# Gating and scattering the second mixture of experts inside the attention loop

**Profiler page.** How to read it: one execution, slowest core, us unless ns; L and a number is a source line. 1 busy time by engine, 2 the same in 40 slices (tenths; PEclk the granted TensorE clock), 3 DMA queues, 4 the chain that set the end, 5 groups by cost and what they waited for, 6 DMA issues and landing times.

```text
span 1693.4 us, 32793 instructions
## 1 busy us (share of the span) xinstructions
PE 1408.9 (83%) x9938; PEld 1068.6 (63%) x9938; DVE 1020.2 (60%) x2877; ACT 889.8 (53%) x1563; POOL 529.8 (31%) x923
## 2 busy tenths in 40 slices
PE   5999998499925789999999999999999873349991
PEld 4788786399913456666666666666666543339990
DVE  4666787222254457787777778777777755502224
ACT  4665665255513446666666667666666550115550
POOL 2443165455512222222112222211220004735551
PEclk9999999599965789999999999999999985569995
DMA  8500011377732210111110111110010000147774
GB/s 286 212 1 1 0 36 38 106 230 224 228 112 63 69 47 17 42 46 46 46 46 16 30 46 46 46 46 24 22 46 17 17 1 27 53 126 223 225 217 151
DMA packets 94847, 138.81 MB, mean 82 GB/s; under 512 B 13955, under 2 KB 71819, under 8 KB 92706
## 3 DMA queue, kind: packets, MB, share of 16 engines
q1 hardware_dynamic: 84050, 120.27, 22.7%
q0 software_dynamic: 9088, 16.88, 2.9%
q10 hardware_dynamic: 1616, 0.53, 0.1%
HBM read 88.66 MB, written 50.79 MB: 82 GB/s over the span
## 4 chain that ended last, share of the span: by engine, by line
PE 50%; DVE 6%; ACT 5%; issue 4%; POOL 4%; DMA 3%; SPq 0%; ACTq 0%; POOLq 0%; DVEq 0%
PE banks L1259 12%; PE banks L1244 11%; PE banks L1219 11%; PE banks L747 4%; PE banks L757 4%; POOL sorted L679 3%; ACT work L1354 3%; PE banks L1266 2%; PE banks L1225 2%; DVE x L947 2%; PE banks L1284 1%; DVE m_rec L1480 1%; DMA shared<-mixed 1%; DVE m_own L1480 1%; ACT q_rec L1349 1%
## 5 line engine op out<-in xcount | busy, mean ns | idle before, releaser
L1354 ACT ACTIVATE work<-banks 128x1024 f32<-128x1024 f32 x384 | 377.7, 1024 | 99.5 <-PE banks L1244 98.7
L1480 DVE TENSOR_REDUCE m_rec<-banks 128x2 fp32r<-128x512 f32 x512 | 334.7, 683 | 75.7 <-PE banks L1219 74.7
L1449 POOL TENSOR_SCALAR parts<-shared,headmask 96x256 fp32r<-96x256 f32 x256 | 117.5, 475 | 464.9 <-PE banks L1225 319.7
L790 ACT ACTIVATE work<-banks,work 128x256 f32<-128x256 f32 x312 | 147.7, 473 | 207.2 <-PE banks L747 207.2
L1219 PE MATMUL banks<-wide,q_rec 96*128 96x512 f32 x512 | 229.1, 456 | 5.1 <-DVE m_rec L1480 4.6
L686 POOL DMA_INDIRECT mixed<-shared,row_index x156 | 153.3, 983 | 169.8 <-DVE shared L922 140.9
L1480 DVE TENSOR_REDUCE m_own<-banks 128x2 fp32r<-128x512 f32 x256 | 169.8, 685 | 48.8 <-PE banks L1219 47.8
L757 PEld LDWEIGHTS banks<-work 128*128 128x128 f32 x1248 | 187.7, 192 | 15.9
L747 PE MATMUL banks<-xn,work 128*128 128x256 f32 x624 | 189.4, 389 | 0.0
L757 PE MATMUL banks<-work 128*128 128x128 f32 x1248 | 188.6, 275 | 0.0
L1244 PE MATMUL banks<-q_rec,wide 128*128 128x256 f32 x1024 | 176.4, 295 | 10.6 <-ACT q_rec L1349 7.0
(11 more groups left out here) (262 smaller groups left out, 2277.2 us busy)
## 6 DMA issues: line engine op xcount, KB each, us to landing
work<-in_experts SPq DMA_DIRECT2D x78, 578.0 KB, 4.1
sorted<-shared SPq DMA_DIRECT2D x16, 1032.0 KB, 17.0
xb<-sorted SPq DMA_DIRECT2D x78, 129.0 KB
shared<-mixed SPq DMA_DIRECT2D x16, 512.0 KB, 3.9
shared<-draft_k SPq DMA_DIRECT2D x48, 128.0 KB, 2.6
shared<-draft_q SPq DMA_DIRECT2D x48, 128.0 KB, 2.6
shared<-draft_rq SPq DMA_DIRECT2D x48, 128.0 KB, 2.6
draft_k<-splits SPq DMA_DIRECT2D x16, 256.0 KB, 2.0
```

The lines of the kernel that those rows point to most:

```text
L790: nc.scalar.activation(b.h[:, n % 2, m, :], bank[:, m, 0:SLOTS], ACT.Gelu, bias=b.wb[:, n % DEPTH, 1024 + m:1025 + m]).then_inc(s["z_gelu" ...
L1354: nc.scalar.activation(b.p[:, k.slot("unit", P_SLOTS), :].rearrange("p (a n) -> p a n", a=2), bank[:, st:st + 2, :], ACT.Exp, scale=SCALE) ...
L1449: ins = nc.gpsimd.tensor_scalar(b.k_own[0:QK, 4 * g + h, :], b.k_parts[:, g, 0:SEQ], b.headmask[0:QK, h:h + 1], 1.0, ALU.mult, ALU.mult)
L1480: nc.vector.reduce_max(cols[:, t, at:at + 2 * step:step], src.rearrange("p (a n) -> p a n", a=2), AX.X).then_inc(s["s_free"], 1)
```

**Timings so far.**

- median of three runs: 1691.31 us
- the profiled execution, its time and its span: 1695.25 us, 1693.4 us
- TensorE busy, share of the span: 1408.9 us, 83%
- VectorE, ScalarE, GpSimd busy: 1020.2, 889.8, 529.8 us
- scatters of the second mixture (line 679): 64, median 958 ns each
- GpSimd, 128x4 power (line 448): 1038 ns
- GpSimd, 128x512 sum (line 483): 1273 ns
- VectorE, 128x512 maximum (line 1480): 683 ns
- TensorE busy in 1480 to 1500 us: 0.00 of 20 us, granted clock 0.50

**Reference program.**

```python
x = x + 0.5 * L0_ffn(norm(x)); x = x + L0_attn(norm(x)); x = x + 0.5 * L0_ffn(norm(x))
x = x + 0.5 * L1_ffn(norm(x))     # mixture of experts, first
x = x + L1_attn(norm(x))          # attention with a recursive pass over two past states and a gate
x = x + 0.5 * L1_ffn(norm(x))     # mixture of experts, second
# L1_ffn, for every row:
logits = xf @ Wr + br                       # 8 experts
topw, sel = top_k(logits, 2); topw = softmax(topw)
h = gelu(xf @ W1[e] + b1[e]); y = h @ W2[e] + b2[e]   # for the two chosen experts
out = sum over the two of topw * y
```

**Modification.** After the second tile of an entry's sum, VectorE also aggregates its statistics; GpSimd computes the inverse deviation, the centred rows and the doubled, normed rows; TensorE transposes them and computes logits, VectorE picks experts and keeps a running count, TensorE and VectorE make ranks and slots, and GpSimd issues four scatters. These events are put into the step order; the twelve looped steps carry them once each. The gate behind attention and its semaphores are gone. The rows of an entry lie in the buffer that the expert blocks load into later. The transposed rows are copied by VectorE here, where ScalarE did it before.

```diff
@@ def step_order
+        yield from (("route", kind, 0, 0, 0) for kind in ("stat", "turn", "logits", "rank", "send", "sent"))
...
-        side[1, last_at] += [("fin", "mix", 1, 0, 0)]
+        side[1, last_at] += [("fin", "mix", 1, 0, 0), ("route", "stat", 0, 0, 0)]
+        side[2, last_at] += [("route", "turn", 0, 0, 0)]
+        side[3, 0] += [("route", "logits", 0, 0, 0)]
+        side[3, min(3, last_at)] += [("route", "rank", 0, 0, 0), ("route", "send", 0, 0, 0)]
...
+    if fin:
+        yield "route", "sent", 0, 0, 0
@@ def att_tensor
+        elif what == "route" and kind == "turn":
+            pe.wait_ge(s["t_rows"], ENTRY_ROWS * k.at("fin") + ENTRY_ROWS)
+            for j in range(BT):
+                mm = pe.transpose(out_s[:, tiles[j]], b.entry_rows[:, j, 0, 0:C], b.ident[:, :])
+            mm.then_inc(s["s_full"], 1)
+            k.mark["route"] = k.at("s")
+        elif what == "route" and kind == "logits":
+            pe.wait_ge(s["s_free"], k.mark["route"] + 1 + S_SLOTS)
+            for j in range(BT):
+                mm = pe.matmul(out_s[:, NE * j:NE * j + NE], b.entry_xT[:, tiles[j]], b.wr[:, :], start=True, stop=True)
+            mm.then_inc(s["s_full"], 1)
+        elif what == "route" and kind == "rank":
+            pe.wait_ge(s["t_hot"], k.at("fin") + 1)
+            pe.matmul(out_s[:, 0:BT * NE], b.lower[:, :], b.taken[:, 0, 0:BT, :].rearrange("p j e -> p (j e)"),
+                      start=True, stop=False)
+            pe.matmul(out_s[:, 0:BT * NE], b.every[:, :], b.running[:, 0:BT, :].rearrange("p j e -> p (j e)"),
+                      start=False, stop=True).then_inc(s["s_full"], 1)
@@ def att_gpsimd
+        if kind == "stat":
...
+            nc.gpsimd.tensor_tensor(r, whole, b.half_power[:, 0:BT], ALU.pow).then_inc(done, 1)
...
+            nc.gpsimd.tensor_tensor(b.entry_rows[:, :, :, 0:C], b.centred[:, :, None, :].to_broadcast(each),
+                                    r[:, :, None, None].to_broadcast(each), ALU.mult).then_inc(s["t_rows"], 1)
...
+        elif kind == "send":
+            pool.wait_ge(s["t_slot"], entry + 1)
+            pool.sem_inc(s["t_going"], 1)
+            for j in range(BT):
+                for n in range(2):
+                    nc.gpsimd.indirect_dma_start(
+                        b.sorted[:, :], bass.IndirectOffsetOnAxis(ap=b.slot[:, j, n:n + 1], axis=0),
+                        b.entry_rows[:, j, n, :], None).then_inc(s["t_sent"], 16)
+        elif kind == "sent":
+            pool.wait_ge(s["t_sent"], ENTRY_SENT * entry + ENTRY_SENT)
+            pool.sem_inc(s["t_clear"], 1)
@@ def att_vector
+            v.wait_ge(s["t_bn"], BT * k.at("fin") + g + 1)
...
+            nc.vector.bn_aggr(b.mv[:, g, :], b.bn[:, g, :]).then_inc(s["t_mv"], 1)
+        elif what == "route" and kind == "turn":
+            v.wait_ge(s["s_full"], k.at("s") + 1)
+            nc.vector.tensor_copy(b.entry_xT[:, :], src[:, 0:SEQ]).then_inc(s["s_free"], 1)
...
@@ def moe_gpsimd, moe_tensor, moe_scalar, moe_vector: everything under "gate" is taken out
-    for c in range(NCH if gate else 0):
-        pool.wait_ge(*s.at("xn_ready", c + 1))
-        pool.wait_ge(*s.at("slot", c + 1))
-        for j in range(CT):
-            for k in range(2):
-                nc.gpsimd.indirect_dma_start(
...
```

More of the change, by code:

```diff
@@ L93 @@
 STATS_SEMS = ["stats", "var", "sd"]
-MOE_SEMS = ["xn_ready", "xt_full", "xt_ready", "lg_full", "lg_ready", "picked", "hot", "counted", "rank_full",
-            "rank", "rank_read", "slot", "rows_0", "rows_1", "rows_2", "rows_3", "total", "table", "listed", "x_0", "x_1", "x_2", "x_3",
+MOE_SEMS = ["xn_ready", "picked", "hot", "counted",
+            "rank", "slot", "rows_0", "rows_1", "rows_2", "rows_3", "total", "table", "listed", "x_0", "x_1", "x_2", "x_3",
             "w_0", "w_1", "w_2", "w_3",
@@ L103 @@
             "x_added", "rt", "rt_diff", "rt_exp"]
-MOE_XT, MOE_LG, MOE_RANK, MOE_TOTAL = (6, 5), 7, 4, 3
+MOE_TOTAL = 3
 BLK_XT, BLK_Y = 4, (5, 6)
@@ L116 @@
 PICKS = 2 * CT + 1
-MOE_COUNTS = {"xn_ready": NCH, "xt_full": NCH, "xt_ready": NCH, "lg_full": NCH, "lg_ready": NCH,
-              "picked": PICKS * NCH, "hot": 2 * NCH, "counted": TILES + 1, "rank_full": NCH, "rank": 2 * NCH,
-              "rank_read": NCH, "slot": NCH, "rows_0": 256, "rows_1": 256, "rows_2": 256, "rows_3": 256, "total": 1,
+MOE_COUNTS = {"xn_ready": NCH, "picked": PICKS * NCH, "hot": 2 * NCH, "counted": TILES + 1, "rank": 2 * NCH,
+              "slot": NCH, "rows_0": 256, "rows_1": 256, "rows_2": 256, "rows_3": 256, "total": 1,
               "table": 19, "listed": 3, "x_0": 160, "x_1": 160, "x_2": 160, "x_3": 144,
@@ L124, with __init__ @@
               "rt": 4, "rt_diff": NCH, "rt_exp": 1}
-GATE_COUNTS = ("xt_full", "xt_ready", "lg_full", "lg_ready", "rank_full", "rank_read")
 class Turn:
-    def __init__(self, sems, stats, turn):
-        self.sems, self.stats, self.turn = sems, stats, turn
+    def __init__(self, sems, turn, routed):
+        self.sems, self.turn, self.routed = sems, turn, routed
     def __getitem__(self, name):
@@ L137, in at @@
     def at(self, name, count):
-        before = 0 if name in GATE_COUNTS else MOE_COUNTS[name]
-        return self.sems[name], count + self.turn * before
+        return self.sems[name], count + self.turn * MOE_COUNTS[name]
 A_AT = tuple(range(NCH))
@@ L647, in moe_sync @@
     sp.wait_ge(*s.at("listed", 3))
-    for slot in range(RING):
-        sp.wait_ge(*s.at(f"rows_{slot}", 16 * 2 * CT * NCH // RING))
+    if s.turn == 0:
+        for slot in range(RING):
+            sp.wait_ge(s[f"rows_{slot}"], 16 * 2 * CT * NCH // RING)
+    else:
+        sp.wait_ge(s.routed["t_sent"], ENTRY_SENT * BATCH)
     for n in range(NBLK):
@@ L669, in moe_sync, with moe_gpsimd @@
         sp.dma_start(b.yl[:, c % 2, :, :], back[c]).then_inc(s[f"back_{c % 2}"], 16)
-def moe_gpsimd(pool, nc, b, s, gate):
-    for c in range(NCH if gate else 0):
-        pool.wait_ge(*s.at("xn_ready", c + 1))
-        pool.wait_ge(*s.at("slot", c + 1))
-        for j in range(CT):
-            for k in range(2):
-                nc.gpsimd.indirect_dma_start(
-                    b.sorted[:, :], bass.IndirectOffsetOnAxis(ap=b.slot[:, c * CT + j, k:k + 1], axis=0),
-                    b.xrow[:, c % RING, j, k, :], None).then_inc(s[f"rows_{c % RING}"], 16)
+def moe_gpsimd(pool, nc, b, s):
     for n in range(NBLK):
@@ L689, in moe_gpsimd, with moe_tensor @@
                 oob_is_err=False).then_inc(s[f"sent_{n % DEPTH}"], 16)
-def moe_tensor(pe, nc, b, s, gate):
+def moe_tensor(pe, nc, b, s):
     bank = b.banks
[L695 to L731, removed]
+    if s.turn == 0:
+        counts = b.before[:, TILES, :]
+    else:
+        pe.wait_ge(s.routed["t_hot"], BATCH)
+        counts = b.running[:, BT, :]
+    pe.matmul(bank[:, MOE_TOTAL, 0:NE], b.every[:, :], counts, start=True, stop=True).then_inc(s["total"], 1)
     def turn_block(n):
@@ L771, in moe_tensor, with moe_scalar @@
                 turn_block(n + 2)
-def moe_scalar(act, nc, b, s, layer, gate):
+def moe_scalar(act, nc, b, s):
     bank = b.banks
[L776 to L783, removed]
+    if s.turn == 0:
+        act.wait_ge(s["rt_diff"], NCH)
+    else:
+        act.wait_ge(s.routed["t_diff"], BATCH)
     nc.scalar.activation(b.rt[:, 1, :], b.rt[:, 0, :], ACT.Exp).then_inc(s["rt_exp"], 1)
@@ L797, in moe_scalar, with moe_vector @@
             gelu(n, m)
-def moe_vector(v, nc, b, s, layer, stats, gate):
+def moe_vector(v, nc, b, s, stats):
     bank = b.banks
[L803 to L816, removed]
     def table():
@@ L883, in weigh @@
         nc.vector.tensor_tensor(w2, w1, ex, ALU.mult).then_inc(steps, 1)
[L885 to L901, removed]
     table()
@@ L965 @@
                          "placed_q", "placed_rq", "pv_done", "pv_saved", "inv", "summed", "half_bg", "kept",
-                         "kept_older", "mix", "x_added"]
+                         "kept_older", "mix", "x_added", "t_zero", "t_bn", "t_bn_read", "t_mv", "t_stat", "t_centred", "t_rows", "t_pick",
+                         "t_diff", "t_hot", "t_slot", "t_going", "t_sent", "t_clear"]
 S_BANKS, ST_BANK, PV_BANK = (0, 1, 7), 2, 6
@@ L972 @@
 P_SLOTS = 6
+ENTRY_STATS, ENTRY_ROWS, ENTRY_PICKS, ENTRY_SENT = 7, 2, 11, 16 * 2 * BT
 def maxima(kind, g):
@@ L1120, in count_event @@
         pass
+    elif what == "route":
+        k.add("s", int(kind in ("turn", "logits", "rank")))
     elif kind in ("k", "q", "rq"):
@@ L1192, in body @@
     def body(what, kind, g, u, t, e):
-        uses_s = what in ("max", "flip") or what != "place" and kind in ("k", "q", "rq")
+        uses_s = (what in ("max", "flip") or what == "route" and kind in ("turn", "logits", "rank")
+                  or what != "place" and kind in ("k", "q", "rq"))
         uses_st = what in ("turn", "unit", "prep", "own", "mid", "past", "fin") and not uses_s
@@ L1329, in body @@
     def body(what, kind, g, u, t, e):
```

(139 more changed lines are left out.)

**Outcome.** The kernel now needs 1.6% less time.

The changed kernel takes 1662.78 us, the median of four runs (1661.15 to 1668.59), against 1691.96 us for the kernel before in the same session. The ratio is 0.9835, with a 95% interval of 0.9809 to 0.986. The profiled execution took 1668.59 us, with a span of 1666.8 us; it is the slowest of the four.

What follows compares the result with a forecast made beforehand. Where the change acts, GpSimd's one-by-one scatters were taken as the bound, and TensorE in the attention loop. 1691 less 82 from the tail plus 35 (15 entries at 2.3) gave 1644 us; predicted 1645, range 1618 to 1672.

Steps and rivals of the forecast that it cites:

- A tail of about 30 us instead of 112: Between attention's last row and the experts' first wide matmul: only the last entry's own chain stays, a gain of 82 us.
- Statistics and rows: In the tail, the last entry's variance and rows on GpSimd were to take about 6 us.
- the road from the last landing to the first wide matmul: In the tail, the stretch after the last scatter lands was to stay at 9.5 us.
- The new matmuls cost TensorE 1.3 us an entry: In the attention loop, logits, two transposes and ranks add some 1.3 us an entry to TensorE, in full on the path.
- The forecast of 0.45 us for four: In the loop, an entry's four logit matmuls take about 0.45 us at full clock; eight took 1.72 at half clock.
- GpSimd has room in the loop: In the attention loop, GpSimd has room for the added routing; the sum gave it no cost.
- TensorE is held up by 1 us an entry: In the loop, VectorE gets about 4 us more; TensorE, at most three banks ahead, waits an estimated 1 us an entry.
- The strongest way to the other side: In the loop, VectorE's blocked queue stalls TensorE about 6 us an entry, 7 with late copies; 1714 us; slower given 0.06.

**Why the prediction was nearly right, and which of its terms was not.**

The kernel became 29 us faster, 1662.78 us against 1691.96, because the gate and the scatters of the second mixture left the tail. Between the last sum of attention and the experts' first wide matmul passed 112.4 us before and 26.9 us after, a gain of 85.5 us. The attention loop gave 54.6 us of it back. Forecast were 1645 us with a range of 1618 to 1672; the time lies inside the range, 18 us above its likeliest value.

- A tail of about 30 us instead of 112, a gain of 82: held. It was 26.9 us. Statistics and rows took 5.0 us instead of 6, and the road from the last landing to the first wide matmul 7.8 us instead of 9.5.
- The new matmuls cost TensorE 1.3 us an entry, in full on the path: right in kind, too small. Two transposes, four logit matmuls and four for the ranks show 1.81 us a step (4.3, 6.1, 4.0 and 3.7 us in ten steps, each group's own busy time; the groups overlap a little). The logits' four take 0.61 us at full clock, 0.15 each; the old eight took 1.72 us at half clock, 0.215 each. The forecast of 0.45 us for four took the time of a matmul as halved with the doubled clock; it fell by less than a third.
- GpSimd has room in the loop, so its part was put at nothing: this is the step that failed. It had room in sum (10.9 us busy of a 50.3 us step before, 18.7 of 54.6 after), but not at that place. Its queue stands 13.1 us until the slots are made and then issues scatters for 5 us, and the key and query copies behind them, which had run ahead before, come together and late, while VectorE works on SBUF tiles. VectorE's normalising, 346 ns a tile before, took 1450 ns, and TensorE waited 1.4 us a step for it. Its granted clock fell behind every second such stop, to 0.66 over 5 us behind one of them; the gate's matmuls that stand there took 16.8 us in ten steps instead of 11.9, so the clock cost about 0.5 us a step.
- TensorE is held up by 1 us an entry, since it runs at most three banks ahead of a VectorE that has the pick chain to do: the size was wrong, and for most of it the reason. Waits grew by 1.79 us a step, of which 1.42 are the normalising and only 0.40, the wait of the new transposes for VectorE's maxima, are of the forecast kind; smaller waits moved either way. The slower clock and longer records of old matmuls add 0.69. Added matmuls 1.81, waits 1.79 and these 0.69 make the 4.29 us by which a looped step grew. Over the 15 steps between the first and the last sum it is 3.6 us a step and 54.6 in all, where 2.3 and 35 were forecast: 20 us too little. Between the two profiled executions 26.6 us were gained where 47 were forecast, and these 20 us are the loop's: the 3.5 us that the tail gave beyond its term were lost again ahead of the first sum, where no entry is routed yet. Between the medians it is 18 us. That the time still lies in the range is owed to the width of the range and not to this term.
- The strongest way to the other side was that VectorE's queue stalls TensorE at each hop, 6 us an entry, and that late copies bring this to 7, 1714 us in all. The late copies came, but through VectorE and not through TensorE's wait for the copies themselves, and at less than 2 us a step.

What shows the cause is not the trace of the changed kernel alone. With four stale scatters a step put into the old kernel at the same late place, and nothing else of the change, its loop's step grew by 1.72 us and the kernel from 1690.8 to 1712.5 us; the late copies stretched not the normalising there but the operation just ahead of it, a sum of two SBUF tiles, from 0.22 to 2.78 us, and TensorE waited 1.66 us a step for that. With the changed kernel's normalising moved to ScalarE, and GpSimd as late as it was, the stop and the fall of the clock vanished and the kernel took 1652.6 us, 10 us less; ScalarE's own queue took back 0.8 us a step. With the routing some units earlier the normalising was undisturbed, but the copies then met a sum of two SBUF tiles (1.72 us instead of 0.23), and the kernel took 1656.4 us. Its interval touches that of the changed kernel, so for this one only the step, 54.04 against 54.57 us, is told as a gain; why it gained so little is open in part, as the stretched sum explains 0.4 us of waits a step. No run took both the lateness and the conflict away. An estimate of the step without them is 52.8 us, the 53.58 us of the run with the normalising on ScalarE less the 0.76 us that TensorE waits more for ScalarE there; that is 2.5 us over the old step, and it wasn't measured.

The Trainium skill, page "SBUF — State Buffer", section "Who interferes with whom", says that a tensor_scalar of VectorE that uses both ports, and any operation of it with two SBUF inputs against a GpSimd operation that reads SBUF, contend with GpSimd, and that reductions don't. The traces agree in all three: tensor_scalar 0.35 to as much as 2.58 us, the sum of two tiles 0.22 to 2.78 us and more, reductions at 0.68 us throughout. Which ports an operation used, no run here shows.

**What to carry to other kernels.**

An engine with idle time in sum may have none where a block of work is put. Ask what stands behind the block in its queue, when that work is due, and what it will run beside once it is late. An item that has to wait for its input holds all that stands behind it, for the wait as well as for its own time. When GpSimd gets such an item in a loop, look at the VectorE operations with SBUF sources around it, and not only at who waits for GpSimd; here, moving the item in time moved the conflict to another such operation. The gain in the serial tail could be forecast well from the rows (82 us against 85.5), and the loop's price, 35 against 54.6, was the uncertain part.

**What the runs showed of the hardware.**

- VectorE can be held by a whole run of GpSimd instructions that follow each other closely. In the changed kernel the first normalising at 1049.94 us took 2.58 us instead of 0.35, across two casts and four key copies of GpSimd. The second, beside two more casts, took 0.42, so not every such run holds it for its whole length. The Trainium skill, page "SBUF — State Buffer", section "SBUF: two separate sides", says that whichever starts first has the pair for the whole instruction; here the loser waited through a run of six.
- A stop of TensorE of 1.5 us, in a loop in which it is busy for 94% of the time, was followed by a granted clock of 0.66 over 5 us. The clock fell only at every second step. Why it alternates is open.
- The scatters themselves didn't get slower in the loop: 961 ns each in the median after, 958 before.
